# Cross-attention over chunks of keys: weighted sums and half of the maxima gathered in one block, stationaries 128 columns wide

### What is the reference?

```python
# x (32, 56, 128), ctx (32, 1500, 128), 16 heads of 8, float32
q = relu(layernorm(x) @ Wq + bq); k = relu(ctx @ Wk + bk); v = relu(ctx @ Wv + bv)
scores = einsum('bhqd,bhkd->bhqk', q, k) / sqrt(8)
attn = softmax(scores, axis=-1)
y = einsum('bhqk,bhkd->bhqd', attn, v)
x = x + relu(y @ Wo + bo)
x = x + ffn(layernorm(x))      # latent attention, then 8 experts, top 2, and a shared one
```

### What was edited?

TensorE's step now has two halves. First the key projection, then `pv` of the chunk before, tile by tile, alternating with maxima 0 to 3; each of these four maxima is four matmuls of 32 stationary columns, one for each strip of the array. Then scores, maxima 4 to 7 and values, all with stationaries over the whole width: scores load 128 keys instead of 125 (the stack rows are padded from 500 to 504), and maxima load 128 query columns instead of 112 (28 queries and four zero columns in each 32). The ring of probabilities grows from 3 tiles to 8. The rows of minus the maximum all go to `bank_a`. ScalarE takes over the copy of y and does the keys' relu first in its step; GpSimd takes over the last cut of the maxima and the copies back into `x` and `mv`; the small steps at a batch's end are shifted by up to a chunk.

```diff
-        probs = sb("probs", [128, 3, H * SQ])
-        q_max = sb("q_max", [ROWS, 2, HP * PQ], BF16)
+        probs = sb("probs", [128, NPR, H * SQ])          # NPR = 8
+        q_max = sb("q_max", [ROWS, 2, HP, 4, 32], BF16)
...
@@ gpsimd
+            def last_cut(i, k):
+                b = 2 * i + (k + 1) // 3
+                if k % 3 == 2 and there(b, B):
+                    g.wait_ge(neg_chain, 2 * b + 2)
+                    g.tensor_tensor(max_cut[:, :, 2], max_res[:, :], max_cut[:, :, 1], ALU.subtract)\
+                        .then_inc(maxcut_ready, 1)
...
@@ scalar
+            def keep_y(i, k):
+                b = 2 * i + k // 3 - 1
+                if k % 3 == 0 and there(b, B):
+                    a.wait_ge(pv_done, NT * CPB * (b + 1))
+                    wait(a, y_turned, b)
+                    a.copy(y_raw[:, :], y_bank[:, 0:YW]).then_inc(y_ready, 1)
+
+            def step(i, k):
+                relu_keys(i, k)
+                shift_rows(i, k)
+                keep_y(i, k)
+                turn_back(i, k)
+                for tile in range(NT):
+                    exp(i, k, tile, 0)
+                    exp(i, k, tile, 1)
...
@@ vector
             def step(i, k):
                 parts_of_max(i, k)
-                pair_max(i, k, 0)
-                finish_a(i, k)
...
+                for pair in range(5):
+                    pair_max(i, k, pair)
                 statistics_a(i, k)
...
                 values(i, k)
                 pair_max(i, k, 5)
+                statistics_b(i, k)
                 finish_b(i, k)
+                finish_c(i, k)
                 pair_max(i, k, 6)
                 pair_max(i, k, 7)
...
@@ tensor
-                      m = pe.matmul(s_bank[j % 3][0:TK, PQ * p:PQ * (p + 1)],
-                                    t.k_stack[0:DEEP, k % PERIOD, g, TK * tile:TK * (tile + 1)],
+                      m = pe.matmul(s_bank[j % 3][0:FULL, PQ * p:PQ * (p + 1)],
+                                    t.k_stack[0:DEEP, k % PERIOD, g, TK * tile:TK * tile + FULL],
                                     t.q_turn[0:DEEP, k // 3 % 2, PQ * g:PQ * (g + 1)], start=True, stop=True)
...
-                pe.matmul(m_bank[pair % 2][0:PQ, 0:CH], q_max[:, kk // CPB % 2, PQ * pair:PQ * (pair + 1)],
-                          t.k_stack[0:ROWS, kk % PERIOD, pair, :], start=True, stop=True).then_inc(maxs_done, 1)
+                keys_of = t.k_stack[0:ROWS, kk % PERIOD, pair, 0:CH]
+                if pair < 4:
+                    for c in range(4):
+                        m = pe.matmul(m_bank[pair % 2][32 * c:32 * c + 32, 0:CH], q_max[:, kk // CPB % 2, pair, c, :],
+                                      keys_of, start=True, stop=True)
+                    m.then_inc(maxs_done, 1)
+                else:
+                    pe.matmul(m_bank[pair % 2][:, 0:CH],
+                              q_max[:, kk // CPB % 2, pair, :, :].rearrange("p c q -> p (c q)"), keys_of,
+                              start=True, stop=True).then_inc(maxs_done, 1)
...
             def step(i, k):
-
+                before = (i if k else i - 1, k - 1 if k else PERIOD - 1)
+                keys(i, k)
+                max_rows(i, k)
+                for tile in range(NT):
+                    pv(*before, tile)
+                    max_scores(i, k, tile)
+                y_back(i, k)
                 scores(i, k, 0)
-                max_scores(i, k, 0)
-                pv(i if k else i - 1, k - 1 if k else PERIOD - 1, 3)
-                max_scores(i, k, 1)
-                scores(i, k, 1)
-                out_proj(i, k)
-                max_scores(i, k, 2)
-                pv(i, k, 0)
-                max_scores(i, k, 3)
-                keys(i, k)
                 max_scores(i, k, 4)
                 values(i, k)
+                scores(i, k, 1)
                 max_scores(i, k, 5)
+                y_turn(i, k)
+                out_proj(i, k)
                 scores(i, k, 2)
-                y_turn(i, k)
                 max_scores(i, k, 6)
-                pv(i, k, 1)
-                max_rows(i, k)
+                max_scores(i, k, 7)
                 scores(i, k, 3)
-                max_scores(i, k, 7)
-                pv(i, k, 2)
-                y_back(i, k)
```

More of the change, by code:

```diff
@@ L30 @@
 TK = 125
+KC = 504
+FULL = 128
 NT = CH // TK
@@ L46 @@
 EPS_LN, EPS_RMS = 1e-5, 1e-6
+NPR = 8
 GROUPS = [(0, 3, 0, 0, 0), (3, 3, 1, 0, 25), (6, 3, 2, 0, 50), (9, 3, 3, 0, 75),
@@ L53 @@
 OUT_COL = 128
+MROW = [96, 64]
 FH, FDK = 4, 32
@@ L110, in cross_attention @@
         kp = sb("kp", [D, 3, 3, CH], BF16)
-        probs = sb("probs", [128, 3, H * SQ])
-        q_max = sb("q_max", [ROWS, 2, HP * PQ], BF16)
[L113 to L116, removed]
+        probs = sb("probs", [128, NPR, H * SQ])
+        q_max = sb("q_max", [ROWS, 2, HP, 4, 32], BF16)
+        max_part = sb("max_part", [128, 2, HP, CPB])
+        neg_max = sb("neg_max", [128, HP])
+        max_res = sb("max_res", [128, HP])
+        max_cut = sb("max_cut", [128, HP, 3], BF16)
         y_raw = sb("y_raw", [128, YW])
@@ L158, in cross_attention @@
         ones_spread = sem("ones_spread")
+        pad_zero = sem("pad_zero")
+        x_saved = sem("x_saved")
         var_done = sem("var_done")
@@ L207, in at, with steps @@
             return i * PERIOD + k
-        def steps(eng, step):
+        def steps(eng, step, unrolled=1):
             for k in range(1, PERIOD):
@@ L217, in steps @@
                 step(0, k)
-            with eng.Fori(1, NCH // PERIOD - 1) as i:
+            with eng.Fori(1, NCH // PERIOD - unrolled) as i:
                 for k in range(PERIOD):
                     step(i, k)
-            for k in range(PERIOD):
-                step(NCH // PERIOD - 1, k)
+            for i in range(NCH // PERIOD - unrolled, NCH // PERIOD):
+                for k in range(PERIOD):
+                    step(i, k)
         block = ctx.enter_context(nc.Block())
@@ L246, in step @@
                         stack_q(j // 2, j % 2, slice(B_FIRST, B), q_rest_stacked)
-                load_ctx(i, k + 6)
+                load_ctx(i, k + 7)
                 n = at(i, k + 5)
@@ L253, in step @@
                 if there(n):
+                    cut = n + 1 if k else (i + 1) * PERIOD
                     wait(sp, scores_done, 2 * NT * (n - 5))
-                    sp.wait_ge(kcut_ready, n + 1)
+                    sp.wait_ge(kcut_ready, cut)
                     for s in range(NSLOT):
-                        sp.dma_start(t.k_stack[s:ROWS:NSLOT, (k + 5) % PERIOD, :, :],
+                        sp.dma_start(t.k_stack[s:ROWS:NSLOT, (k + 5) % PERIOD, :, 0:CH],
                                      kp[:, (k + 5) % 3, K_PART[s], :]).then_inc(stack_loaded[(k + 5) % PERIOD], 16)
@@ L295, in _ @@
             step(-1, 0)
-            steps(sp, step)
+            steps(sp, step, unrolled=2)
             for dst, src in ((t.g1[:, :], ins["g1"]), (t.g2[:, :], ins["g2"]), (t.ff_wq[:, :], ins["fWq"]),
@@ L313, in _ @@
             g.wait_ge(ident, 1)
+            g.memset(q_max[:, :, :, :, :], 0.0).then_inc(pool, 1)
             g.memset(t.q_stack[:, :, :, 0:B_FIRST, :].rearrange("p g h b q -> p (g h) (b q)").bitcast(U32), 0)\
@@ L323, in _ @@
                 g.wait_ge(q_zero, 2 + c)
+            g.wait_ge(pool, 2)
             def step(i, k):
@@ L331, in step @@
                     wait(g, scores_done, 2 * NT * CPB * (b - 1))
+                last_cut(i, k)
                 n = at(i, k + 6)
@@ L346, in step @@
                         g.wait_ge(q_stacked if b == 0 else q_rest_stacked, 16 * 2 * NSLOT)
-                    g.tensor_copy(grid(q_max[:, kb % 2, :]), q_rows(b)).then_inc(qmax_ready, 1)
+                    g.tensor_copy(q_max[:, kb % 2, :, :, 0:28].rearrange("p g c q -> p (g c) q"), quarters(b))\
+                        .then_inc(qmax_ready, 1)
                 b, kb = 2 * i + k // 3 + 1, k // 3 + 1
@@ L350, in step, with save_x, quarters @@
                     g.tensor_copy(grid(t.q_turn[0:ROWS, kb % 2, :]), q_rows(b)).then_inc(qturn_ready, 1)
+                save_x(i, k)
+            def last_cut(i, k):
[4 more added lines that the diff above has]
+                        .then_inc(maxcut_ready, 1)
+            def save_x(i, k):
+                b = 2 * i + k // 3 - 1
+                if k % 3 != 2 or not there(b, B):
+                    return
+                r, pair = (slice(64, 64 + SQ), i - 1) if k == 2 else (slice(0, SQ), i)
+                if isinstance(pair, int):
+                    xb, mv = t.x[r, pair, :], t.mv[r, pair, :]
+                else:
+                    xb = t.x[r, bass.ds(pair, 1), :].rearrange("p o d -> p (o d)")
+                    mv = t.mv[r, bass.ds(pair, 1), :].rearrange("p o d -> p (o d)")
+                wait(g, kcut_ready, min(at(i, k + 7), NCH) if isinstance(i, int) else at(i, k + 7))
+                cuts = 2 * i + (k + 1) // 3 + 1
+                wait(g, maxcut_ready, min(cuts, B) if isinstance(i, int) else cuts)
```

(92 more changed lines are left out.)

### What does the profiler show before the change?

How to read it: one execution, slowest core, us unless ns; L and a number is a source line. 1 busy time by engine, 2 the same in 40 slices (tenths; PEclk the granted TensorE clock), 3 DMA queues, 4 the chain that set the end, 5 groups by cost and what they waited for, 6 DMA issues and landing times. The chain is left out here.

```text
span 1099.0 us, 31857 instructions
## 1 busy us (share of the span) xinstructions
PE 1008.4 (92%) x11130; PEld 687.9 (63%) x11130; DVE 862.7 (78%) x2029; ACT 590.6 (54%) x1169; POOL 408.2 (37%) x377
## 2 busy tenths in 40 slices
PE   1569999999999999999999999999999998588998
PEld 0336666666666666666666666666666666375665
DVE  7657777888777787877777788778787771888998
ACT  1216666666666666666666666666666656353221
POOL 5334444444444444444444444444444420201000
PEclk9869999999999999999999999999999999799999
DMA  3464444444444444444444444444444420000001
GB/s 81 100 179 109 122 114 114 112 116 114 119 115 119 115 118 116 112 112 112 112 114 115 118 115 118 116 118 116 114 112 112 112 66 1 22 2 1 23 22 33
DMA packets 109371, 106.07 MB, mean 97 GB/s; under 512 B 14215, under 2 KB 108551, under 8 KB 109334
## 3 DMA queue, kind: packets, MB, share of 16 engines
q1 hardware_dynamic: 109334, 105.58, 36.6%
HBM read 28.01 MB, written 0.92 MB: 26 GB/s over the span
## 5 line engine op out<-in xcount | busy, mean ns | idle before, releaser
L443 DVE TENSOR_REDUCE max_part<-m_bank 112x1 f32<-112x500 f32 x768 | 506.5, 674 | 147.8 <-PE m_bank L683 138.7
L373 ACT ACTIVATE probs<-s_bank 125x448 f32<-125x448 f32 x768 | 375.4, 541 | 188.8 <-PE s_bank L666 186.5
L683 PE MATMUL m_bank<-k_stack,q_max 96*112 96x500 bf16 x768 | 304.0, 398 | 27.0 <-DVE max_part L443 22.5
L337 POOL TENSOR_TENSOR kp<-k,kp 128x500 bf16<-128x500 f32 x96 | 109.5, 1140 | 480.0 <-ACT kp L397 400.4
L699 PE MATMUL y_sum<-probs,v_aug 125*25 125x168 f32 (+1 forms) x4608 | 256.8, 298 | 0.2 <-ACT probs L373 0.2
L666 PEld LDWEIGHTS s_bank<-q_turn,k_stack 99*125 99x125 bf16 x3072 | 226.7, 139 | 44.6 <-issue 21.4
L666 PE MATMUL s_bank<-q_turn,k_stack 99*125 99x112 bf16 x3072 | 247.8, 224 | 1.1 <-ACT q_turn L405 0.6
L699 PEld LDWEIGHTS y_sum<-probs,v_aug 125*25 125x25 f32 (+1 forms) x4608 | 136.6, 101 | 105.6 <-issue 65.3
L683 PEld LDWEIGHTS m_bank<-k_stack,q_max 96*112 96x112 bf16 x768 | 99.9, 130 | 108.4 <-issue 51.1
L393 ACT ACTIVATE k<-bank_b,bk 128x500 f32<-128x500 f32 x96 | 65.0, 677 | 167.0 <-PE bank_b L715 167.0
L725 PEld LDWEIGHTS bank_a<-wv,cT 128*125 128x125 f32 x768 | 101.9, 192 | 28.1 <-issue 24.2
(11 more groups left out here) (172 smaller groups left out, 807.1 us busy)
## 6 DMA issues: line engine op xcount, KB each, us to landing
k_stack<-kp SPq DMA_DIRECT2D x576, 125.0 KB, 2.4
cT<-in_ctx SPq DMA_DIRECT2D x96, 250.0 KB, 2.8
q_stack<-qp SPq DMA_DIRECT2D x12, 210.0 KB
w<-in_W SPq DMA_DIRECT2D x27, 64.0 KB, 1.9
out<-x SPq DMA_DIRECT2D x8, 112.0 KB
x<-in_x SPq DMA_DIRECT2D x2, 336.0 KB
x<-in_x SPq DMA_DIRECT2D x2, 112.0 KB
q_stack<-qp SPq DMA_DIRECT2D x12, 14.0 KB
```

What stands on the lines that cost most here:

```text
L337: g.tensor_tensor(kp[:, k % 3, 1, :], k32[:, k % 2, :], kp[:, k % 3, 0, :], ALU.subtract)
L373: a.activation(probs[0:TK, (NT * k + tile) % 3, HALF * half:HALF * (half + 1)], s_bank[j % 3][0:TK, 0:HALF], ACT.Exp, scale=SCALE).then_in ...
L443: v.tensor_reduce(max_part[:, kk // CPB % 2, pair, kk % CPB:kk % CPB + 1], m_bank[pair % 2][0:PQ, 0:CH], AX_X, ALU.max).then_inc(max_read, 1)
L683: pe.matmul(m_bank[pair % 2][0:PQ, 0:CH], q_max[:, kk // CPB % 2, PQ * pair:PQ * (pair + 1)], t.k_stack[0:ROWS, kk % PERIOD, pair, :], sta ...
```

### How fast was the old version?

| | |
|---|---|
| median of 3 runs | 1100.05 us (1098.34 to 1100.95) |
| the profiled execution | 1100.74 us, span 1099.0 us |
| PE busy | 1008.4 us (92%) |
| PE weight loads (PEld) | 687.9 us (63%) |
| DVE (VectorE) busy | 862.7 us (78%) |
| ACT (ScalarE) busy | 590.6 us (54%) |
| POOL (GpSimd) busy | 408.2 us (37%) |
| an exponential, 125x448 (L373) | 541 ns, x768 |
| granted TensorE clock, mean | 0.973 |

### What happened to the run time?

Change in run time: -8.7%.

The changed kernel took 1004.01 us (median; 1003.16 to 1004.64) against 1099.87 us: a ratio of 0.9129, with a 95% interval of 0.9113 to 0.9145. That is 96 us less.

The account below looks back on a forecast made before the run. TensorE was taken to bound the chunks. Strips (0.6 us a chunk) and wide score loads (0.4) save 96 us, crowding gives back 10: about 86 us less than 1099.87, so 1014 us, range 960 to 1065 at 8 in 10.

Parts of the forecast that it names:

- TensorE bounds the chunks, so what it is spared comes off the time: In the chunks, TensorE is busy 98.5 of 100 us; time it is spared comes off the total until VectorE binds.
- A pair of sum and maximum goes from 0.90 us to 0.75, 0.6 us a chunk, 58 us: In the block, one strip passage instead of four and maxima in pieces overlapping the sum's last strips save 0.6 us a chunk.
- Wide loads bring 0.4 us a chunk, 38 us: In the scores, loads of 128 columns instead of 125 may cut eight matmuls from 0.46 to 0.35 us, 0.4 a chunk.
- The crowding gives back 10 us: Little VectorE slack, two banks of maxima and ScalarE's exponentials in a burst cost 0.1 us a chunk, 10 us in all.
- VectorE leaves little slack: In a chunk of 7.9 us VectorE has about 6.5 us of work, 5.4 of it eight reductions.
- The way to the other side: Second-half scores wait for exponentials, the block for reductions, wide loads bring nothing: chunk 9.1 us, time 1120 us; slower 0.09.

### Why was the prediction right?

The main cause of the 96 us is that TensorE, which bounds the chunks, needs 7.92 us of matmuls for a chunk instead of 8.92. Most of it comes from strips: with the four maxima of the block put back to one matmul each over the whole width, and nothing else undone, 55 of the 96 us were lost. Stationaries of 128 columns bring the second part: with 125 and 124 columns instead, 19 us were lost. With both undone the new order and division of work kept 10 us.

**TensorE bounds the chunks, so what it is spared comes off the time: right.** It was busy 98.5 of 100 us before and 98.7 after, both at the full 2.4 GHz clock (granted 1.00). The chunks gave 102 us, and 4 came back ahead of them. There the granted clock was lower (0.50, the 1.2 GHz level, from 60 to 80 us instead of 0.76), but the new order also puts the first sum elsewhere; which of the two cost the 4 us is not shown.

**A pair of sum and maximum goes from 0.90 us to 0.75, 0.6 us a chunk, 58 us: right in size.** The block of four pairs takes 2.89 us, and 3.56 with whole-width maxima; that run lost 55 us. Two mechanisms were named: fewer passages between the whole width and strips, and pieces of a maximum that begin while the last strips of the sum run. The first is at work. With the key projection moved into the middle of the block, one more passage in and out, the same work took 4.60 us instead of 4.32. The Trainium skill has it in TensorEngine Tiling (Array Packing), Key Properties: changing the tiling mode drains TensorE, changing the tile within a mode does not. The trace agrees: in the kernel before, 0.31 us from a whole-width maximum to a sum, 0.21 from one to scores.

The second is seen, but by the starts it saved nothing. Two pieces of a maximum start at 505.19 us, with the sum's 17-column matmuls, and the other two at 505.39, when the 17-column ones are through. But a sum has six products on four strips, so two strips carry a 25-column product, a 17-column one and a piece of the maximum one after another. An estimate from the rows: a streamed float32 column takes 0.85 ns (eight times 128 columns of the value projection in 0.87 us, 507.02 to 507.89). Each product is two matmuls, of 168 or of 112 streamed columns, so the two products take 0.48 us; with 0.21 for the maximum that is 0.69, which is the measured pair. With whole-width maxima the pair takes 0.91, so the way in and out of strips costs 0.22. The prediction counted only the way in, 0.10. Three such round trips fewer are 0.66 us a chunk, all of the 0.67 by which the block got shorter.

**Wide loads bring 0.4 us a chunk, 38 us: the mechanism was right, the term was too large.** Loads went from 138 to 98 ns, but eight scores from 0.46 us only to 0.40, not to 0.35. Undoing the width cost 19 us in the changed kernel, and padding the scores alone made the old kernel 23 us faster. The prediction wanted 14 of a short matmul's 58 ns; 8 came off, and 50 were left. It left out how long the columns take to stream: a maximum of 500 columns took 0.21 us, so 112 columns take an estimated 47 ns and eight such matmuls 0.38 us, more than the 0.35 of the prediction. The Trainium skill has the rule in TensorE: Matmul & The Clock Gate, Weight-path perf modes — Fast Weight Load (FWL) and DoubleRow: the fast load is on when there are exactly 128 weights and they are not fp32. The trace agrees on the bound: 136 ns for 124 columns, 97 for 128, of the same maxima.

**The crowding gives back 10 us: wrong in sign.** The new order and the work moved off VectorE, with the old matmuls, made the kernel 10 us faster, not slower. That term was mis-sized by 20 us. A further 12 us, little above the noise, stood in no term: the two main parts undone together cost 86 us, singly 74. Between the sums a pair with a maximum of 112 columns takes 0.03 to 0.04 us more than with one of 128. Against the forecast of 86 us less stand 3 and 19 us too much (strips, loads) and 20 and 12 too little, 96 in sum: errors that largely cancelled, by luck, brought 1014 us so near 1004.

**VectorE leaves little slack: true as a share, but it did not bind in the block.** Its reductions ran gapless in the block, 0.69 us apart at 0.68 each. With those four cut to half the columns the time stayed, at a ratio of 0.9116 against 0.9129. The pace of 0.69 is that of the two strips worked out above. In the second half of the step, in the chunk shown, one maximum did wait 0.3 us for a reduction.

**The way to the other side, scores waiting in the second half and the block for reductions, came only in small part.** In the chunk shown one group of scores waits 0.3 us for an exponential (508.50 to 509.18 for what takes 0.40 elsewhere); in the next chunk none does. The order depends on the keys coming first. With the key projection 1.6 us later (2.06 us behind the last scores instead of 0.44), ScalarE's relu and the row shift behind it delayed the scores by 31 us in all, and maxima waited 11 us for reductions.

What stays open: that fewer passages alone gave the 55 us is worked out from starts (0.22 us a round trip, and 0.28 measured with the moved projection); a kernel with pieces on strips but the passages of before was not tried. Nor was the new order split from the work moved between engines, which together gave the 10 us.

### What carries over to other kernels?

Where TensorE is full, read the starts of successive groups, not the lengths: what a short matmul costs depends on what stands before it. Gather all work on strips into one block, cut a neighbouring matmul into pieces for the same strips if that keeps it inside the block and saves a passage, and pad bfloat16 stationaries of 120-odd columns to 128. Then put first in the step what a long chain on another engine hangs on: moving one projection by two pairs cost more here than the padding had brought.

### What did the runs show of the hardware?

- A bfloat16 load of 128 columns took 96 to 100 ns, of 124 or 125 columns 136 to 138, of 112 columns 129, and of 32 columns 95 (the pieces of the maxima). Of these the loads just short of 128 columns were the slowest.
- A passage from the whole width to strips and back cost 0.22 us by the starts of pairs (0.91 against 0.69) and 0.28 us with one more passage in a chunk. Inside strips, the strip with the most to stream set the pace.
- Matmuls on different strips do not start in the order in which they are issued. The kernel issues all six of a sum's products, then four pieces in the order of strips 0 to 3. In the trace two pieces start at 505.19 us, ahead of the sum's 17-column matmuls (505.20), which were issued earlier, and the next two at 505.39. The Trainium skill, in TensorE: Matmul & The Clock Gate, The mechanism, has matmuls start strictly in program order; this trace shows otherwise for column strips. One of the early two is the last issued, which carries the semaphore's increment. The increment still came behind all four. The kernel with half the reductions shows it: the late pieces start at 505.71 and end at 506.09, VectorE is free from 505.88 (its reduction of 0.42 us before began at 505.46), and the next one starts at 506.15.
- In the block VectorE and TensorE both came to 0.69 us a pair, and only the run with half the reduction told which of them sets the pace.
